# Unnormalized rows through centered weights in the front of a graph layer, and the gamma product on GpSimd

### What does this kernel compute?

```python
def _layernorm(x):                       # per row, eps 1e-5
    return (x - mean(x)) / sqrt(var(x) + eps)

def _L0_gnn_ref(x, edge_index, W, att_src, att_dst, bias, gamma, beta):
    xl = (x @ W).reshape(n, H, C)                        # H, C = 8, 32
    a_src = einsum('nhc,hc->nh', xl, att_src)
    a_dst = einsum('nhc,hc->nh', xl, att_dst)
    # each node also has an edge to itself
    logits = leaky_relu(a_src[src] + a_dst[dst], 0.2)
    alpha = ex / denom[dst]                              # softmax over a node's incoming edges
    out = segment_sum(xl[src] * alpha[:, :, None], dst).reshape(n, H * C) + bias
    return (out - mu) / sqrt(var + eps) * gamma + beta

xn = _layernorm(x)
x = x + _L0_gnn_ref(xn, ...) + _L0_mix_ref(xn, ...)
x = x + _L0_ffn_ref(_layernorm(x), ...)                  # routed by the mean of all rows
```

### What does the change do?

In the front no normalized copy of the rows is made. The raw rows are transposed and multiplied. The mean's part of the product is taken out by centering the columns of the weights: TensorE sums the columns with a matrix of ones, and VectorE subtracts the mean of each column (row sum of x - mean times W is x times the centered W). The reciprocal deviation of each row is applied by ScalarE as the scale of its eviction. The product of W with the attention vectors goes from VectorE to GpSimd. GpSimd adds the graph bias to each evicted tile of `acc` before it is stored; since the softmax weights sum to one, the bias comes out of the aggregation whole. In the combining stage GpSimd's bias adds are gone, ScalarE normalizes from `acc` into `mixed`, and GpSimd makes the product with gamma for the first six blocks, tile by tile, each followed by the sum of the tile before. VectorE makes that product for the last block.

```diff
--- before.py
+++ after.py
...
@@ -135,7 +135,7 @@
 
         w_xl = sb("w_xl", [P, 2, 2, QKV0], F32R)
         xin = sb("xin", [P, XS, SUP, D])
-        xn = sb("xn", [P, XNS, D])
+        graph_bias = sb("graph_bias", [P, D])
         xnT = sb("xnT", [P, RING, 2, 2, P], F32R)
         mv = sb("mv", [P, T, 2])
         bn = sb("bn", [P, SUP, 6])
...
@@ -196,6 +194,9 @@
                 STATISTICS[(s - 2) * SUP + 1 + n] = (s, lo, hi)
             SCALES[(s - 2) * SUP + 5] = s
 
+        def arrivals(s):
+            return 16 * (s // XS + (1 if s % XS else 0)) + (16 if s == NS - 1 else 0)
+
         def tiles(s):
             return slice(s * SUP, (s + 1) * SUP)
 
@@ -235,8 +236,8 @@
         def _(sp):
             def load(s):
                 if s >= XS:
-                    sp.wait_ge(s_xnp, (s - XS + 1) * len(POOL_TILES))
-                    sp.wait_ge(s_xna, (s - XS + 1) * len(ACT_TILES))
+                    sp.wait_ge(s_tp, (s - XS + 1) * SUP)
+                    sp.wait_ge(s_var, s - XS + 1)
                 for t0, t1, r in pieces(s, ((0, SUP),)):
                     sp.dma_start(xin[0:r, s % XS, t0 - s * SUP:t1 - s * SUP, :], node_rows(x, t0, t1, r)
                                  ).then_inc(s_x[s % XS], 16)
@@ -261,7 +262,7 @@
                 if s + XS < NS:
                     load(s + XS)
                 for t0, t1, r in pieces(s, ((0, SUP),) if s < NS - 1 else ((0, 3), (3, 5), (5, SUP))):
-                    sp.wait_ge(s_xl, t1)
+                    sp.wait_ge(s_cols, 2 + t1)
                     sp.dma_start(node_rows(xl_dram, t0, t1, r), acc[0:r, t0:t1, :]).then_inc(s_xls, 16)
                     if t1 == T - SUP + 3:
                         sp.wait_ge(s_extra, 64)
@@ -281,29 +282,23 @@
 
         @block.gpsimd
         def _(pool):
-            def normalize(t):
-                s, g = t // SUP, t % SUP
-                if g == POOL_TILES[0]:
-                    pool.wait_ge(s_scale, s + 1)
-                if g in POOL_TILES:
-                    if t >= XNS:
-                        pool.wait_ge(s_tp, t - XNS + 1)
-                    nc.gpsimd.tensor_scalar(xn[:, t % XNS, :], xin[:, s % XS, g, :], mv[:, t, 0:1],
-                                            row_scale[:, t:t + 1], ALU.subtract, ALU.mult).then_inc(s_xnp, 1)
-
             nc.gpsimd.iota(iota_i[:], pattern=[[1, P]], base=0, channel_multiplier=0)
             nc.gpsimd.iota(part_i[:], pattern=[[0, 1]], base=0, channel_multiplier=1)
             nc.gpsimd.iota(start_i[:], pattern=[[P, 2 * HALF_X]], base=P, channel_multiplier=0)
             nc.gpsimd.iota(edge_i[:], pattern=[[HALF_X, 2]], base=1, channel_multiplier=1).then_inc(s_iota, 1)
-            for t in range(SUP):
-                normalize(t)
-            pool.wait_ge(s_node, 1)
-            for t in range(SUP, T):
-                normalize(t)
-                c, odd = divmod(t - SUP - 1, 2)
-                if not odd and 0 <= c < PC:
+            pool.wait_ge(s_w, 16)
+            pool.wait_ge(s_att, 48)
+            nc.gpsimd.tensor_tensor(att_w, w[:, :, 0:D].unsqueeze(2).to_broadcast([P, 2, 2, D]),
+                                    att[:].unsqueeze(1).to_broadcast([P, 2, 2, D]), ALU.mult).then_inc(s_attw, 1)
+            for t in range(T):
+                c, odd = divmod(t, 2)
+                if t == 0:
+                    pool.wait_ge(s_node, 1)
+                if not odd and c < PC:
                     nc.gpsimd.tensor_scalar(group_f[:, c, GE:], group[:, c, GE:], -1.0, tile_node[:, c:c + 1], ALU.mult,
                                             ALU.add).then_inc(s_dstf, 1)
+                pool.wait_ge(s_xl, t + 1)
+                nc.gpsimd.tensor_tensor(acc[:, t, 0:D], acc[:, t, 0:D], graph_bias[:], ALU.add).then_inc(s_cols, 1)
                 if t in PICK_AT:
                     pool.wait_ge(s_half, 1)
                     kind, j = divmod(PICK_AT.index(t), 2)
@@ -329,7 +324,7 @@
                 return done
 
             def arrived(s):
-                dve.wait_ge(s_x[s % XS], 16 * (s // XS + (1 if s % XS else 0)) + (16 if s == NS - 1 else 0))
+                dve.wait_ge(s_x[s % XS], arrivals(s))
 
             def moments(s):
                 for g in range(SUP):
@@ -339,12 +334,12 @@
 
             def scale(s):
                 dve.wait_ge(s_dev, s + 1)
-                link(V.reciprocal(row_scale[:, tiles(s)], row_scale[:, tiles(s)]))
-                for g in ACT_TILES:
-                    t = s * SUP + g
-                    done = V.tensor_scalar(row_shift[:, t:t + 1], mv[:, t, 0:1], row_scale[:, t:t + 1], -1.0, ALU.mult,
-                                           ALU.mult)
-                done.then_inc(s_scale, 1)
+                V.reciprocal(row_scale[:, tiles(s)], row_scale[:, tiles(s)]).then_inc(s_scale, 1)
+
+            def center(at, sums, n):
+                dve.wait_ge(s_cols, n)
+                link(V.scalar_tensor_tensor(out=w[:, :, at], in0=sums.unsqueeze(1).to_broadcast([P, 2, sums.shape[1]]),
+                                            scalar=-1.0 / D, in1=w[:, :, at], op0=ALU.mult, op1=ALU.add))
 
             def low(t):
                 dve.wait_ge(s_high, t + 1)
@@ -457,21 +452,20 @@
                                             in1=quarter[:, :, 0] if k == 1 else pack[:], op0=ALU.mult, op1=ALU.add))
             dve.wait_ge(s_xa, 16)
             statistics(0, 0, 3)
+            for t in range(AHEAD):
+                low(t)
             dve.wait_ge(s_xb, 16)
             link(statistics(0, 3, SUP))
             moments(0)
-            dve.wait_ge(s_w, 16)
-            dve.wait_ge(s_att, 32)
-            link(V.tensor_tensor(att_w, w[:, :, 0:D].unsqueeze(2).to_broadcast([P, 2, 2, D]),
-                                 att[:].unsqueeze(1).to_broadcast([P, 2, 2, D]), ALU.mult))
+            dve.wait_ge(s_attw, 1)
+            V.tensor_reduce(w[:, :, D:QKV0].rearrange("p k (a h) -> p k a h", a=2),
+                            att_w.rearrange("p k a (h c) -> p k a h c", c=C), X, ALU.add).then_inc(s_attw, 1)
             scale(0)
-            link(V.tensor_reduce(w[:, :, D:QKV0].rearrange("p k (a h) -> p k a h", a=2),
-                                 att_w.rearrange("p k a (h c) -> p k a h c", c=C), X, ALU.add))
+            center(slice(0, D), bank[6][:, 0:D], 1)
+            center(slice(D, QKV0), bank[7][:, 0:2 * H], 2)
             link(V.tensor_copy(w_xl[:, 0, :, :], w[:, :, 0:QKV0]))
             V.tensor_tensor(w_xl[:, 1, :, :], w[:, :, 0:QKV0], w_xl[:, 0, :, :].bitcast(F32), ALU.subtract
                             ).then_inc(s_wxl, 1)
-            for t in range(AHEAD):
-                low(t)
             for t in range(T):
                 s, g = t // SUP, t % SUP
                 if t + AHEAD < T:
@@ -514,14 +508,16 @@
         def _(pe):
             def transposes(t):
                 s, g = t // SUP, t % SUP
-                if g in ACT_TILES:
-                    pe.wait_ge(s_xna, s * len(ACT_TILES) + ACT_TILES.index(g) + 1)
-                else:
-                    pe.wait_ge(s_xnp, s * len(POOL_TILES) + POOL_TILES.index(g) + 1)
+                if t == 0:
+                    pe.wait_ge(s_xa, 16)
+                elif t == 3:
+                    pe.wait_ge(s_xb, 16)
+                elif g == 0:
+                    pe.wait_ge(s_x[s % XS], arrivals(s))
                 if t >= AHEAD:
                     pe.wait_ge(s_low, t - AHEAD + 1)
                 for k in range(2):
-                    last = nc.tensor.transpose(turned(t)[:, k * P:(k + 1) * P], xn[:, t % XNS, k * P:(k + 1) * P],
+                    last = nc.tensor.transpose(turned(t)[:, k * P:(k + 1) * P], xin[:, s % XS, g, k * P:(k + 1) * P],
                                                ident[:])
                 last.then_inc(s_tp, 1)
 
@@ -558,6 +554,14 @@
             pe.wait_ge(s_ident, 1)
             for t in range(AHEAD):
                 transposes(t)
+            pe.wait_ge(s_w, 16)
+            for k in range(2):
+                last = nc.tensor.matmul(bank[6][:, 0:D], ones[:], w[:, k, 0:D], start=k == 0, stop=k == 1)
+            last.then_inc(s_cols, 1)
+            pe.wait_ge(s_attw, 2)
+            for k in range(2):
+                last = nc.tensor.matmul(bank[7][:, 0:2 * H], ones[:], w[:, k, D:QKV0], start=k == 0, stop=k == 1)
+            last.then_inc(s_cols, 1)
             for t in range(T):
                 if t + AHEAD < T:
                     transposes(t + AHEAD)
@@ -591,14 +595,6 @@
                 act.wait_ge(s_tp, t + 1)
                 nc.scalar.copy(flat(xnT[:, t % RING, HIGH, :, :]), turned(t)).then_inc(s_high, 1)
 
-            def normalize(s, n):
-                if n == 0:
-                    act.wait_ge(s_scale, s + 1)
-                g = ACT_TILES[n]
-                t = s * SUP + g
-                nc.scalar.activation(xn[:, t % XNS, :], xin[:, s % XS, g, :], ACT.Identity, bias=row_shift[:, t:t + 1],
-                                     scale=row_scale[:, t:t + 1]).then_inc(s_xna, 1)
-
```

(144 more changed lines are left out.)

### What does the profiler show before the change?

One profiled execution on the slowest core, in us unless ns is written; L12 is line 12 of the kernel. 1 busy time (PEld: TensorE's weight loads), 2 busy tenths in 40 slices (PEclk: granted clock), 3 DMA queues, 4 the chain that ended last, 5 costly groups with the idle time before them and its releaser, 6 DMA issues. The chain is left out here.

```text
span 2483.7 us, 66747 instructions
## 1 busy us (share of the span) xinstructions
PE 2249.5 (91%) x12527; PEld 1784.9 (72%) x12528; DVE 1801.0 (73%) x5281; ACT 1501.9 (60%) x4518; POOL 1666.4 (67%) x1810
## 2 busy tenths in 40 slices
PE   6799999999999999999999999989989894699998
PEld 5676767667777776677777767767667673689997
DVE  7676767677777787776766667778777778866666
ACT  5656666667656665566666666666666662255554
POOL 6777777777777777777777777777777775532220
PEclk9889999999999999999999999899999996599999
DMA  7444444444444444444444444444444440010001
GB/s 205 119 112 122 119 123 123 123 127 124 113 110 110 111 111 110 110 110 110 110 111 110 111 109 111 121 123 123 122 122 124 122 120 23 2 42 16 30 16 45
DMA packets 123164, 254.84 MB, mean 103 GB/s; under 512 B 32168, under 2 KB 72390, under 8 KB 122950
## 3 DMA queue, kind: packets, MB, share of 16 engines
q0 software_dynamic: 75200, 211.53, 31.2%
q1 hardware_dynamic: 34190, 27.98, 3.9%
q10 hardware_dynamic: 13560, 13.07, 1.7%
HBM read 239.44 MB, written 13.01 MB: 102 GB/s over the span
## 5 line engine op out<-in xcount | busy, mean ns | idle before, releaser
L856 POOL DMA_INDIRECT ed_rows<-xl_dram,ed_idx x1564 | 1485.5, 950 | 495.2 <-issue 414.9
L1385 PE MATMUL bank<-ed_rows,ed_hot 128*128 128x264 f32 x3224 | 1005.9, 428 | 105.1 <-DVE acc L1192 100.1
L1192 DVE TENSOR_TENSOR acc<-acc,bank 128x264 f32 x1612 | 689.3, 428 | 228.0 <-issue 128.8
L1385 PEld LDWEIGHTS bank<-ed_rows,ed_hot 128*128 128x128 f32 x3224 | 543.2, 197 | 313.6 <-DVE acc L1192 191.5
L1186 DVE TENSOR_TENSOR ed_rows<-ed_rows,bank 128x512 f32<-128x512 f32 (+1 forms) x806 | 543.7, 675 | 178.5 <-issue 99.7
L973 ACT COPY ed_hotT<-bank 128x512 f32<-128x512 f32 x403 | 236.3, 586 | 663.7 <-PE bank L1356 663.7
L1374 PEld LDWEIGHTS bank<-node_logit,ed_hotT 128*128 128x128 f32 x3224 | 455.5, 193 | 194.3 <-issue 167.6
L1374 PE MATMUL bank<-node_logit,ed_hotT 128*128 x3224 | 504.8, 269 | 27.9 <-issue 12.2
L986 ACT ACTIVATE ed_apart<-iota_row,dst_loc 128x128 f32<-128x128 f32 x1612 | 515.3, 394 | 3.6
L1356 PE MATMUL bank<-ident,ed_hot 128*128 128x128 f32 x1612 | 258.6, 286 | 7.4 <-ACT ed_hot L990 7.3
L990 ACT ACTIVATE ed_hot<-ed_apart 128x512 f32<-128x512 f32 x403 | 253.8, 630 | 12.8
(11 more groups left out here) (277 smaller groups left out, 1942.9 us busy)
## 6 DMA issues: line engine op xcount, KB each, us to landing
ed_rows<-xl_dram SPq DMA_DIRECT2D x3072, 1.0 KB
ed_rows<-xl_dram,ed_idx POOLq DMA_INDIRECT x1564
ed_key_exp<-in_x ACTq DMA_DIRECT2D x47, 256.0 KB
xl_dram<-acc SPq DMA_DIRECT2D x6, 924.0 KB
out<-ex_res SPq DMA_DIRECT2D x6, 896.0 KB
fr_xin<-in_x SPq DMA_DIRECT2D x5, 896.0 KB, 7.5
ex_w_in<-in_L_ffn_W SPq DMA_DIRECT2D x2, 512.0 KB, 4.2
ex_res<-in_L_ffn_W SPq DMA_DIRECT2D x2, 512.0 KB, 6.6
```

The source lines that it names most:

```text
L856: nc.gpsimd.indirect_dma_start(out=rows[:, m, :], out_offset=None, in_=xl_dram, in_offset=bass.IndirectOffsetOnAxis(ap=idx[:, m:m + 1], ax ...
L1192: V.tensor_tensor(into, into, bank[m % 2][:, 0:ROW], ALU.add).then_inc(s_added, 1)
L1385: nc.tensor.matmul(bank[m % 2][:, 0:ROW], hot[:, q.ring % U, m, :], rows_of(q)[:, row, :], start=True, stop=True).then_inc(s_sum, 1)
```

### How fast was the old version?

| | |
|---|---|
| time, median of 3 | 2483.11 us (2479.78 to 2483.23) |
| the profiled execution's own time | 2485.48 us |
| its span in the trace | 2483.7 us |
| granted TensorE clock, mean | 0.948 |
| first transposes, first product with W | 13.4 us, 16.1 us |
| last product with W ends | 82.2 us |
| first gather of edge rows begins | 87.3 us |
| combining stage begins | 2070.9 us |
| last block's shift is ready | 2165.8 us |

### Faster or slower?

New time over old: 0.9967, so close to no change.

The kernel with the change takes 2473.77 us (median of 7, 2471.22 to 2476.77) beside 2483.11 us for the kernel before (median of 7, 2477.65 to 2487.75). The ratio is 0.9967, 95% interval 0.9954 to 0.998: faster by about 9 us, where 20 us were forecast. The execution in the trace took 2476.77 us, the longest of the seven; its span is 2475.0 us and its mean granted clock 0.949.

The account below looks back on a forecast made before the run. The untouched edge stage is most of the span, in series with front and combining stage, where VectorE sets the pace. The sum was 2483.1 - 15.5 (combining stage) - 4.5 (front) = 2463.1 us, range 2455 to 2473.

Parts of the forecast that it names:

- VectorE's block of 12.0 us: Combining stage: VectorE sets the pace; with six of seven gamma products moved to GpSimd, its block falls to about 10.0 us.
- GpSimd's product: Combining stage: costs what its bias add did, 0.726 us; with the sum's 0.685 us, 9.9 us for seven tiles.
- The rival that would have made the kernel slower: Combining stage: GpSimd's product at 1.251 us, blocks of 13.6 us, about 9 us lost, time near 2489 us; slower 0.02.
- 15.5 us for the combining stage: Combining stage: total gain forecast, 12 us from six blocks and 3.5 us from its opening.
- The opening: Start of the combining stage: loses VectorE's three bias adds and the wait for the bias row, estimated gain 3.5 us.
- The six blocks: Combining stage: six blocks whose gamma products leave VectorE, forecast to give 12 us.
- 4.5 us gained in the front: Front, ahead of the edge stage: net gain of 4.5 us, after a 2.5 us charge for its later end.
- The waits in the loop: Front's loop: TensorE's waits for ScalarE, GpSimd and VectorE ahead of transposes of normalized rows go, some 6 us.
- The start: Front: first product may come 1 us earlier, since centering steps replace most of what it waited for.
- The tail: Front's end: last extra edges fetched after tile 45's add, extra table and last row store later; 2.5 us charged.
- The scaling in the evictions: Front: the scaling in the evictions was charged nothing.

### Why was the prediction right and where it went wrong?

The change makes this kernel faster by 9.3 us (2483.11 to 2473.77 us), and the cause is the combining stage: VectorE set its pace with four large passes over each block (two of statistics, the division, the gamma product), and one of them, the 2.01 us product with gamma, moved to GpSimd for six of seven blocks. Timed alone, the new combining stage brought 12.9 us (ratio 0.9948, 0.9929 to 0.9967), and the new front alone cost about 4 to 5 us (ratio 1.002, 1.001 to 1.0031). The forecast was 2463 us, within 2455 to 2473; the measured time lies just above that range.

**Right: the direction and the mechanism of the combining stage.** The forecast took VectorE's block of 12.0 us down by 2.0 and priced GpSimd's product by its bias add, 0.726 us. The product measured 0.729 us, product and sum fit GpSimd, and the blocks came 10.5 us apart (one of them 12.5). The rival that would have made the kernel slower, a GpSimd product at 1.25 us, did not occur.

**Wrong in size: 15.5 us for the combining stage.** It shrank by 11.6 us in the trace of the change and by 13.4 to 13.5 in five other profiles of the same stage (86.8 to 86.9 us against 100.36). The term was a sum of two. The opening, estimated at 3.5 us, gave 2.7: from the stage's first transfer to the first addition of epsilon it took 8.38 us before and 5.71 after. The six blocks, forecast at 12 us, gave 8.9 in that trace and 10.8 in the others. What was left out there is that the busier GpSimd holds VectorE up. The addition of epsilon to seven variances a partition takes 0.17 us by itself; beside GpSimd's products and sums it took 0.69 us at one of its two places in a block, and once 2.67 us, until four GpSimd instructions in a row were over. With its output in PSUM it took 0.17 us every time, blocks came 9.92 us apart and the stage was 83.9 us long, 16.5 us less than before. The blocks then gave 13.8 us, more than the 12 forecast, and covered what the opening lacked; in the kernel before, too, this addition had taken up to 0.68 us. The Trainium skill, "SBUF — State Buffer", section "Who interferes with whom", says that a VectorE instruction in a mode that uses two SBUF ports and a GpSimd instruction shut each other out for the whole instruction, and that any operand in PSUM rules the mode out is stated in "VectorE: DVE Perf Modes", section "Why PSUM operands drop a tier". This trace agrees with both (0.69 against 0.17 us), but here the wait did not always end with the one GpSimd instruction that was running.

**Wrong in sign: 4.5 us gained in the front.** The first gather of edge rows came at 91.38 instead of 87.32 us, 4.06 us later, where 4.5 us earlier were forecast. Three terms of the sum missed, 8.6 us together.

- The waits in the loop, forecast -6 us, measured -1.65. The forecast read all idle time of TensorE ahead of the transposes of normalized rows as removable. The waits for ScalarE and GpSimd there, 4.6 us, did go, but 3.3 us came back ahead of other work: from 2.5 to 4.4 us ahead of the transposes of the edge tables, from 1.1 to 2.5 us for VectorE's low parts. Between 24 and 70 us TensorE finished no more instructions than before (294 against 297), though its granted clock there was 1.00 against 0.96. The slower start took 1.3 us more: the first three products took 5.73 us from the first's start to the fourth's, against 4.43. ScalarE's queue was a suspect, since it waits for VectorE's variances at each block. With the square roots of the variances two tiles later these waits fell from 8.6 to 0.2 us and the loop from 64.38 to 62.04 us, of which only 1.1 us lies past the third product. So that queue explains a part. The scaling in the evictions was charged nothing: it makes ScalarE's two evictions of a tile 0.2 us longer, about 10 us over 49 tiles, where 12 normalizations of 0.61 us in the loop went away. Which of the in-order queues holds the rest was not isolated.
- The start, forecast -1 us, measured +1.17. The product of W and the attention vectors on GpSimd ran from 10.94 to 13.28 us, and VectorE's addition of epsilon beside it lasted 2.14 us, to 13.30. It is the same hold as in the combining stage. With the product back on VectorE, the first product began at 16.36 instead of 17.31 us. The rest, 0.2 us against the kernel before, is no more than the scatter of this start in five kernels with the whole change's front (17.10 to 17.34 us), and its cause was not isolated.
- The tail, forecast +2.5 us, measured +4.54. The late fetch of the last extra edges was foreseen. Not foreseen was that each fetch (0.91 to 1.19 us) lengthens a queue of bias adds that GpSimd works off at 0.70 us a tile, while a tile comes every 0.97 us or more: with a fetch every fourth tile it catches up on almost nothing, and the last add ended at 84.82 us, 3.1 us after the last product. The last row stores were issued 4.0 us later in relation to the last product, and took about 0.6 us longer to land. With the four fetches in a block behind tiles 28 to 31, the distance from the last product to the first gather fell from 9.69 to 6.96 us, against 5.15 before, but in a loop 5 us longer. With the same block, the roots later and the attention product back on VectorE, in a loop of 61.91 us, it was 7.60, so the late fetches make about 2 of the 4.54 us. Some 2.4 us are left without them: there the last add ended 1.5 us after the last product, and the last stores were issued behind it. Moved by only four tiles, the fetches gave 8.16 us: the queue was as long, a fetch issued at 79.06 us was still awaited at 83.3, and the first gather came only 0.29 us earlier.

**What stays open.** The edge stage, which the change does not touch, lasted from 1974.1 to 1984.5 us in the profiled executions, the shortest at a granted clock of 0.955, taken over the whole execution, and the others at 0.948 to 0.953. So a few us of the front can't be followed to the end of one execution, only in timed runs. With the four edits together (attention product on VectorE, roots later, fetches in an early block, epsilon added into PSUM), the first gather came at 86.13 us and the kernel took 0.9937 of the time before (0.9921 to 0.9954), where the whole change takes 0.9967. The two stages gained 16.5 and 1.2 us in the trace, which would be a ratio of 0.9929. The interval holds it, and also the 0.9948 of the new combining stage alone, so no timed run shows that the front's share of these edits came through.

### What carries over to other kernels?

Before work goes to GpSimd, look for small VectorE instructions from SBUF to SBUF with one tensor input that will run beside it: here such an addition waited for one GpSimd instruction as a rule, and once for four in a row, and its output in PSUM freed it. The idle time that a trace puts down to one producer is no forecast of what its removal gives: here 4.6 us of it went and 3.3 came back ahead of other work; compare how many instructions the engine finishes in the stretch. When a step is put between an eviction and its store, count the engine's whole queue at the end of the loop, with the transfers it issues, and not only the step.

### What did the runs show of the hardware?

- A VectorE instruction of 0.17 us lasted up to 2.67 us, and one of about 0.6 us lasted 3.28 us, each until a back-to-back sequence of four or five GpSimd tensor-tensor instructions had ended. At other times it got through after one (0.69 us). What decides between the two was not isolated.
- ScalarE's eviction of 128x264 from PSUM costs 0.485 us with a scale per partition, against 0.381 us as a copy, and 0.268 against 0.172 us for 128x8 (medians). The Trainium skill, "ScalarE: Activation LUTs", section "What ACT_TABLE_LOAD costs", gives about 93 ns for each such operand, and the trace agrees (104 and 96 ns).
- The first products of six matmuls took 1.70 us each and later ones 1.00, though the granted clock reads 1.00, the 2.4 GHz level, over both. Before, TensorE ran eight transposes from 13.38 us on and only the first product took that long (then 1.10). After, with its work in pieces and an idle gap of 1.18 us just ahead, the first two took 1.70, and the third 1.70 in the trace of the change and 1.34 to 1.66 in four other kernels that are the same up to that point. No run isolates the cause.
